# Moving a weight cast-and-retile loop from its own phase into the first attention phase

## The diff under test

The loop of p1c, unaltered, is issued at the start of the attention phase of the first sequence (p3_0). The phase p1c is gone. GpSimd's queue, which has no other instruction in p3, issues the 1024 DMAs there; p4_0 now is the first phase that waits for them.

```diff
-            p.start_phase("p1c")
-            for wsrc, wdst, tag in ((w1t, w1tb, "pw1"), (w3t, w3tb, "pw3")):
-                for hb in range(32):
-                    for dt in range(NT):
-                        p.dma("pool", f"{tag}{(hb * NT + dt) % 3}",
-                              wdst[hb, :, dt * 256:(dt + 1) * 256],
-                              wsrc[dt * 128:(dt + 1) * 128, hb * 256:(hb + 1) * 256])
-            p.flush()
...
             if "p3" in stages:
                 p.start_phase(f"p3_{b}")
+                if b == 0 and "p1" in stages:
+                    for wsrc, wdst, tag in ((w1t, w1tb, "pw1"), (w3t, w3tb, "pw3")):
+                        for hb in range(32):
+                            for dt in range(NT):
+                                p.dma("pool", f"{tag}{(hb * NT + dt) % 3}",
+                                      wdst[hb, :, dt * 256:(dt + 1) * 256],
+                                      wsrc[dt * 128:(dt + 1) * 128, hb * 256:(hb + 1) * 256])
```

## The program it belongs to

```python
def reference(x, Wq, bq, Wk, bk, Wv, bv, Wo, W1, W2, W3):
    x = x + _layernorm(attention(_layernorm(x), Wq, bq, Wk, bk, Wv, bv, Wo))
    x = x + _layernorm(ffn(_layernorm(x), W1, W2, W3))
    return x

# ffn
    up_gate = jnp.einsum('bsd,hd->bsh', x, W1)
    up_lin = jnp.einsum('bsd,hd->bsh', x, W3)
    hidden = jax.nn.silu(up_gate) * up_lin
    hidden = fwht(hidden)
    out = jnp.einsum('bsh,dh->bsd', hidden, W2)
```

## The kernel as it stood

| what | us |
|---|---|
| time, median of 2 runs | 11655.95 (11523.67 to 11788.24) |
| the profiled execution's own time | 11564.66 |
| its span, slowest core (core 4) | 11563.0 |
| spans of the 8 cores | 11485.2 to 11563.0 |
| PE / DVE / ACT / POOL busy | 8478.0 / 2942.7 / 2169.7 / 1756.6 |
| mean granted TensorE clock of the 8 cores | 0.867 to 0.869 |

### One profiled run, no edit

One profiled execution on the slowest core, in us unless ns is written; L12 is line 12 of the kernel. 1 busy time (PEld: TensorE's weight loads), 2 busy tenths in 40 slices (PEclk: granted clock), 3 DMA queues, 4 the chain that ended last, 5 costly groups with the idle time before them and its releaser, 6 DMA issues.

```text
span 11563.0 us, 96040 instructions; the slowest of 8 cores (11485.2 to 11563.0 us)
## 1 busy us (share of the span) xinstructions
PE 8478.0 (73%) x33956; PEld 3425.7 (30%) x34560; DVE 2942.7 (25%) x4099; ACT 2169.7 (19%) x2967; POOL 1756.6 (15%) x3364
## 2 busy tenths in 40 slices
PE   3820068666739766678969969979879699699897
PEld 0100033111214211134424424334334244243342
DVE  4820133555342455431111010011011110100101
ACT  0000111555330455521010010010010100100100
POOL 1167513000003100000110110200201101102102
PEclk9999998565769656589989989989989899899998
DMA  9899923000333100054344344343443433433434
GB/s 208 210 124 96 100 51 59 8 8 0 98 113 50 31 8 8 15 155 146 133 145 153 126 151 153 121 156 141 134 155 134 143 153 127 146 152 126 156 146 128
DMA packets 497542, 1291.01 MB, mean 112 GB/s; under 512 B 132402, under 2 KB 304434, under 8 KB 406962
## 3 DMA queue, kind: packets, MB, share of 16 engines
q0 software_dynamic: 410112, 981.68, 33.6%
q1 hardware_dynamic: 86962, 303.15, 7.8%
HBM read 1276.18 MB, written 218.10 MB: 129 GB/s over the span
## 4 chain that ended last, share of the span: by engine, by line
PE 41%; DMA 8%; DVE 3%; issue 3%; ACT 2%; POOL 0%; DVEq 0%; ACTq 0%; POOLq 0%; SPq 0%
PE PSA L786 15%; PE PSA L780 14%; DMA B3B<-w2pt 7%; PE PSA L821 5%; PE PSB L821 4%; DMA B3F<-xmid 1%; DVE B3F L201 1%; PE PSA L652 1%; PE PSB L652 1%; DVE BIG L836 1%; DVE B3F L862 1%; ACT B3F L207 1%; ACT B3F L204 1%; ACT B3F L856 1%; DMA BIG<-wot 0%
## 5 line engine op out<-in xcount | busy, mean ns | idle before, releaser
L780 PE MATMUL PSA<-BIG 128*128 128x512 bf16 x7864 | 3001.2, 382 | 509.5 <-DVE BIG L795 473.6
L786 PE MATMUL PSA<-BIG 128*128 128x512 bf16 x8192 | 3124.3, 381 | 20.8 <-DVE BIG L752 2.2
L780 PEld LDWEIGHTS PSA<-BIG 128*128 128x128 bf16 x8192 | 805.8, 98 | 1495.0 <-issue 540.9
L821 PE MATMUL PSA<-B3B,BIG 128*128 128x512 bf16 x4009 | 1061.8, 385 | 235.9 <-DMA B3B<-w2pt 161.1
L795 DVE TENSOR_TENSOR BIG<-B3F,PSA 128x512 bf16<-128x512 f32 x512 | 352.3, 688 | 3137.8 <-ACT B3F L792 3094.3
L786 PEld LDWEIGHTS PSA<-BIG 128*128 128x128 bf16 x8192 | 805.5, 98 | 979.4 <-issue 23.8
L821 PE MATMUL PSB<-B3B,BIG 128*128 128x512 bf16 x4016 | 1061.4, 385 | 4.2
L549 PE MATMUL PSB<-B3B,BIG 128*65 128x512 bf16 x1408 | 647.1, 628 | 499.1 <-DVE B3F L580 499.1
L792 ACT ACTIVATE B3F<-PSA 128x512 f32<-128x512 f32 x512 | 305.7, 597 | 3154.7 <-PE PSA L780 2942.1
L519 DVE SCALAR_TENSOR_TENSOR B3F<-rb,PSA 128x1024 f32<-128x1024 bf16 (+1 forms) x768 | 829.1, 1126 | 128.3 <-PE PSA L508 125.3
L344 PE MATMUL PSB<-idb,B3B 128*128 128x128 bf16 x512 | 59.7, 309 | 1065.9 <-issue 722.6
(11 more groups left out here) (86 smaller groups left out, 6188.3 us busy)
## 6 DMA issues: line engine op xcount, KB each, us to landing
BIG<-w1tb POOLq DMA_DIRECT2D x256, 1024.0 KB, 6.2
BIG<-w3tb POOLq DMA_DIRECT2D x256, 1024.0 KB, 8.4
B3B<-w2pt POOLq DMA_DIRECT2D x1024, 256.0 KB, 3.1
B3F<-xin SPq DMA_DIRECT2D x64, 1024.0 KB, 6.8
B3F<-xmid SPq DMA_DIRECT2D x64, 1024.0 KB, 6.9
BIG<-w2t POOLq DMA_DIRECT2D x64, 512.0 KB, 10.6
ubuf<-BIG SPq DMA_DIRECT2D x64, 512.0 KB, 9.2
BIG<-ubuf POOLq DMA_DIRECT2D x128, 256.0 KB, 4.7
```

Source lines behind the costliest of these rows:

```text
L780: E.matmul(PA(b2), W1B[s][:, d * 256 + h2 * 128: d * 256 + h2 * 128 + 128], XN2T[:, d * 512:(d + 1) * 512], start=(d == 0), stop=(d == NT ...
L786: E.matmul(PA(b2), W3B[s][:, d * 256 + h2 * 128: d * 256 + h2 * 128 + 128], XN2T[:, d * 512:(d + 1) * 512], start=(d == 0), stop=(d == NT ...
L821: E.matmul(ps[:, b2 * 512:(b2 + 1) * 512], hidT[:, h2 * 512 + n * 128: h2 * 512 + n * 128 + 128], W2PS[s][:, d * 512:(d + 1) * 512], start ...
```

## Forecast, written ahead of the run

The prediction took DMA alone to bound the core from 651 to 1348 us, and the chain between engines to bound the attention; 11564.66 - 697 + 25 gave about 10890 us, with 8 chances in 10 between 10790 and 11070.

## Timing with the edit

Change in run time: -6.2%.

| what | before | after |
|---|---|---|
| time, median of all runs, us | 11956.88 (10 runs, 11523.67 to 12672.3) | 11184.88 (12 runs, 10843.4 to 11824.61) |
| ratio of after to before | | 0.938, 95% interval 0.9275 to 0.9486 |
| span of core 6 in the profiled execution, us | 11530.8 | 10845.2 |

The rows of after are of core 6 (cores 4 to 7 of that execution: 10802.1 to 10845.2 us).

The account below looks back on a forecast made before the run.

Parts of the forecast that it names:

- The mechanism: Before the first projection phase, 697 us of DMA-only copies leave the path by moving into the first sequence's attention.
- The sum: Whole kernel: 11564.66 us minus 697 us of copies plus 25 us of added wait, about 10890 us.
- The range: Whole kernel: 8 chances in 10 that the time lies between 10790 and 11070 us.
- the sum's first term: Whole kernel before the change: 11564.66 us, the time from which the forecast subtracted and added.
- The added wait: Start of the first attention: TensorE's 26 us wait for the first chunk's q tiles doubles, about 25 us more.
- later chunks hide their loads: First attention: q tiles after the first chunk are loaded more than a hundred us ahead, so add no wait.
- The slack: First attention, 1912 to 2890 us: copies need 697 of 978 us, leaving 281 us before the next phase waits.
- the nearer bad case: First attention: copies slowed by half to 1045 us cost 67 us more, giving about 10960 us.
- the worst: First attention: copies take about 1675 us, 2.4 times their old time; the kernel stays at about 11565 us.
- The rival that the copies slow down beside running engines: First attention: GpSimd's issue, instruction fetches or q loads compete; at 1675 us no gain; chance of within 2% 0.03.

## Looking back

### Why the prediction was right or wrong

**The mechanism was right.** The main cause of the gain is that 697 us of copies from DRAM to DRAM, during which no compute engine had an instruction and for which every later phase waited, now run beside the attention of the first sequence, which hardly uses DMA (share 0.03) and leaves GpSimd's queue empty. On one core the stretch ahead of the first projection phase fell from 1348.0 to 648.2 us, 699.8 us; all other stages together changed by +14.2 us, of which the attention has +10.8. The span fell by 685.6 us (11530.8 to 10845.2), and the ratio of undisturbed runs is 0.938 (0.9275 to 0.9486). That it is the place and not the missing phase boundary was shown by two runs: with half of the copies back in a phase of their own, an empty stretch of 359 us returned and the time rose by about 370 us; with all of them at the start of the projection phase, TensorE waited 545.6 us for weight loads queued behind them, and the time rose by some 530 to 600 us.

**The sum was right for an execution like the one it started from.** It took the 11564.66 us of the one profiled execution, subtracted the 697 us of the copies and added 25 us of wait: about 10890 us. Of the 12 executions after the change, the two in which both dies were granted a mean TensorE clock of 0.858 to 0.860 took 10843.4 and 10882.69 us.

**The range was wrong for the median, and the step that failed is the sum's first term.** The median of all 12 executions, 11184.88 us, lies outside 10790 to 11070. The sum used 11564.66 us as if it were the typical time, and put the scatter between executions at nothing, without a reason. In its place the runs showed a kernel before the change with a median of 11956.88 us over ten executions (11523.67 to 12672.3), 392 us above that term. The two executions known beforehand already spoke against it: from the slower one, 11788.24 us, the same sum gives about 11116 us, above the range's upper end. They didn't show how large the scatter would be. The difference of the two medians, 772 us, is not the 686 us of the traces, since each median holds a mix of executions of its own. Why they scatter so, the runs leave open.

**The added wait was sized too high.** The attention's q tiles (its queries) come by DMA in chunks of 32 loads, and TensorE waits for the first chunk. The forecast doubled that wait, from 26 by about 25 us; it grew by 11.3, from 26.1 to 37.4 us. One ground of the doubling was misread: the load of 12.3 us that the forecast took for one among the copies was a weight load of the next phase, issued at 1347.74 us, when the DMA engines had been idle for some 4 us after the last copy. Loads that did run beside the copies landed in 8.2 us (median) instead of 2.4. But the 32 loads overlap, so the latency of one doesn't multiply: those of the first chunk were issued over 24.0 us instead of 20.3, 3.7 us more, and the other 7.6 us fit the later landing of the last one. That later chunks hide their loads was right: no further wait for q tiles is in this attention. The Trainium skill, DMA: Bandwidth & Descriptors, section "Queues, rings and completion order", says that a DMA engine takes turns between the queues that have work for it; the trace agrees so far that the q loads of the other queue landed in 8.2 us beside the copies, 3.4 times their 2.4 us alone, and did not wait for the copies to end.

**The slack was larger than stated.** Slack is the time that the attention still has when the copies are done. The forecast put the attention's end at 2890 us and the slack at 281 us. But before the change the next phase's first weight load came at 2975.1 us, so the stage has 1062 us; after it, with the copies at 718 us, 354 us were left. The copies slowed by 3% (697 to 718 us), not by the half that the forecast priced as the nearer bad case, nor by the 2.4 times of the worst.

**The rival that the copies slow down beside running engines** did not come about. GpSimd's issue of the 1024 copies was busy 519.33 us in the empty phase and 524.91 us in the attention, with VectorE busy 382.74 of the 718 us. A single issue did last longer on this core, 757 to 838 ns (medians) instead of 515 to 517, but on core 7 beside the same attention it lasted 517 to 525 ns, and the copies took as long there: 704.7 us from the first issue to the last, and 703.2 on core 6. The Trainium skill, SBUF — State Buffer, section "SBUF: two separate sides", names a case in which VectorE locks GpSimd out of writing descriptors: two-port modes of VectorE. The Trainium skill, SBUF — State Buffer, section "Who interferes with whom", says that a VectorE instruction with at most one SBUF input outside those modes doesn't do so. Here each of VectorE's 640 instructions in the attention takes at most one input from SBUF and one from PSUM; 384 of them are the bias addition (rb lies in SBUF, PSA in PSUM):

```profile
L519 DVE SCALAR_TENSOR_TENSOR B3F<-rb,PSA 128x1024 f32<-128x1024 bf16 (+1 forms) x384 | 414.3, 1125 | 63.2 <-PE PSA L508 63.0
```

The trace doesn't show which mode they ran in; the 3% by which the copies slowed agrees with no lock-out to speak of. Nor did the attention's engines suffer beyond the first wait: its last matmul started 1068.1 us after the stage's start with the copies beside it, 1066.5 us with the copies issued twice, and 1057.6 us before the change; the 10.5 us more are about the 11.3 us by which that wait grew.

**What the gain is bounded by.** With twice the copies in the attention the stage could no longer hold them: they took 1416 us, the 342 us of them after the attention's end held nothing else, and the time rose by 329 us. So the copies are nearly free only up to the stage's length.

### What to carry to other kernels

A stretch in which the profile shows DMA at its full share and every compute engine at zero can be worth nearly its whole length (here 686 of 697 us) if its transfers are moved beside a stage with low DMA share. Read three things first: that the stage is longer than the transfers (here 1062 against 697 us), that nothing in it stands behind them in the same queue (the projection phase's weight loads did, and TensorE waited 545.6 us), and that their consumer comes later (here it does by the order of the program; the opposite was not tried). Price what is added by the first wait that the stage has for its own loads, not by the latency of one load. When a median of several runs is to be forecast, begin at the spread of the runs of before and not at the one profiled execution, and if there are only two of them, keep the range wide.

### What the hardware showed that was not expected

- The copies' price for the attention did not grow with their number: the stage took 1061 us with none, 1070 with 512 and 1072.9 with 1024, and its last matmul started after nearly the same time with 2048 as with 1024 (1066.5 and 1068.1 us). It is one wait at the start (about 26 us without copies; 35.7 with 512, 37.4 with 1024, 35.2 with 2048).
- The copies didn't lower TensorE's mean granted clock in the attention: on core 4 it is 0.56 in the first 705 us and 0.53 in the last 335 to 343 us, with the copies, which fill the first part, as without them. Core 6's mean over the span fell from 0.867 to 0.859, which doesn't mean a slower clock anywhere: the empty phase, at 1.00, is gone, and (0.867 x 11530.8 - 699.8) / (11530.8 - 699.8) is 0.858. Nor is the clock of an idle stretch its own: the empty phase, behind matmuls at 1.00, shows 1.00 (2.4 GHz), and the empty 342 us behind the attention, with the copies issued twice, show 0.50 (1.2 GHz).
